# Attention stacks for head pairs on two halves of the array, in three buffers, projected two batches ahead

### Which function is being tuned?

```python
q = split_heads(query @ Wq + bq)          # query = layernorm(x)
k = split_heads(key @ Wk + bk)            # key = value = ctx
v = split_heads(value @ Wv + bv)
attn = jnp.einsum('bhqd,bhkd->bhqk', q, k) * SCALE
attn = jax.nn.softmax(attn, axis=-1)
x = jnp.einsum('bhqk,bhkd->bhqd', attn, v)
x = x.transpose(0, 2, 1, 3).reshape(B, Nq, C)
return x @ Wo + bo
...
x = x + _L0_xattn_ref(_layernorm(x, axis=-1), ctx_1024, ctx_1024, ...)
x = x + _L0_ffn_ref(_layernorm(x, axis=-1), ...)
```

### What was edited?

- `q_stack` and `k_stack` hold 8 blocks per side instead of 16 heads: a head uses 49 rows from row 0 or from row 64, by (head // 2) % 2, so that its products use one half of the array's rows. The zero rows, and what cleared them, are gone, and so is the DMA of zeros.
- The stacks and the values have three buffers instead of two; loads, k, q and v of batch i + 2 (LEAD) are done in iteration i, at the same steps as those of batch i + 1 before. There is one iteration more at the start.
- Each stack DMA is now two, one per side; so is each place_m. SyncE's order is otherwise the same.
- The weights' columns are permuted on the host to match the sides.
- The engines' programs are written out for all iterations instead of looping over the middle ten.

```diff
+    LEAD = 2
+    RING = 3
+    SIDES = 2
+    BLOCKS = HEADS // SIDES
-    qs = [sb(f"q_stack{p}", [P, HEADS, TOK], F32R) for p in range(2)]
-    ks = [sb(f"k_stack{p}", [P, HEADS, TOK], F32R) for p in range(2)]
+    qs = [sb(f"q_stack{p}", [P, BLOCKS, TOK], F32R) for p in range(RING)]
+    ks = [sb(f"k_stack{p}", [P, BLOCKS, TOK], F32R) for p in range(RING)]
...
-    BANKS = ({"attnT": -2, "k": 1, "v": 1, "oT1": -1},
-             {"proj": -2, "xT": 1, "q": 1, "oT0": -1},
+    BANKS = ({"attnT": -2, "k": LEAD, "v": LEAD, "oT1": -1},
+             {"proj": -2, "xT": LEAD, "q": LEAD, "oT0": -1},
...
+    def stacked(rows, b, h, depth):
+
+        base = 64 * (h // 2 % SIDES)
+        return rows[b % RING][base:base + depth, h // QUAD * 2 + h % 2, :]
...
-        def stack(par, name, natural, dst, part):
-
-            to = dst[par][part * HD:(part + 1) * HD]
-            sp.dma_start(to.bitcast(F32), natural[:].bitcast(F32)).then_inc(s[name], 16)
...
+        def stack(b, name, natural, dst, part):
+            for side in range(SIDES):
+                row = 64 * side + part * HD
+                sp.dma_start(dst[b % RING][row:row + HD].bitcast(F32),
+                             natural[:, side, :].bitcast(F32)).then_inc(s[name], 16)
+
+        def place_m(b, g):
             at_least(sp, s["m_row_done"], b, NQ, g + 1)
-            sp.dma_start(qs[(par + lag) % 2][M_ROW:M_ROW + 1, QUAD * g:QUAD * (g + 1), :].bitcast(F32),
-                         m_row[:, g, :].bitcast(F32)).then_inc(m_placed[g % 2], 16)
...
+            for side in range(SIDES):
+                row = 64 * side + M_ROW
+                sp.dma_start(qs[b % RING][row:row + 1, 2 * g:2 * g + 2, :].bitcast(F32),
+                             m_row[2 * side:2 * side + 2, g, :].bitcast(F32)).then_inc(m_placed[g], 16)
...
             if active(i):
-                place_m(i, par, 0, 0)
-                place_m(i, par, 0, 1)
...
-            if active(i + 1):
-                at_least(sp, s["scoresT_filled"], i - 1, HEADS, HEADS)
-                at_least(sp, s["k_lo_done"], i + 1, 1, 1)
-                stack(nxt, "k_stacked", k_hi, ks, 0)
-                stack(nxt, "k_stacked", k_lo, ks, 1)
-                stack(nxt, "k_stacked", k_hi, ks, 2)
-            if active(i + 1):
-                at_least(sp, s["q_lo_done"], i + 1, 1, 1)
-                stack(nxt, "q_stacked", q_hi, qs, 0)
-                stack(nxt, "q_stacked", q_hi, qs, 1)
-                stack(nxt, "q_stacked", q_lo, qs, 2)
-
-                sp.dma_start(qs[nxt][M_ROW:M_ROW + 1].bitcast(F32), zeros[:]).then_inc(s["q_stacked"], 16)
+                place_m(i, 0)
+                place_m(i, 1)
+            if active(i + LEAD):
+                b = i + LEAD
+                at_least(sp, s["scoresT_filled"], b - RING, HEADS, HEADS)
+                at_least(sp, s["k_lo_done"], b, 1, 1)
+                stack(b, "k_stacked", k_hi, ks, 0)
+                stack(b, "k_stacked", k_lo, ks, 1)
+                stack(b, "k_stacked", k_hi, ks, 2)
+                at_least(sp, s["q_lo_done"], b, 1, 1)
+                stack(b, "q_stacked", q_hi, qs, 0)
+                stack(b, "q_stacked", q_hi, qs, 1)
+                stack(b, "q_stacked", q_lo, qs, 2)
             if active(i - 2):
                 at_least(sp, s["xn2_done"], i - 2, 1, 1)
                 sp.dma_start(xn2_dram[i - 2], xn2[:]).then_inc(s["xn2_stored"], 16)
...
             if active(i):
-                place_m(i, par, 0, 2)
...
+                place_m(i, 2)
...
+        def wait_for_exp(b, h):
+            if h % QUAD == 0:
+                at_least(pe, m_placed[h // QUAD], b, M_DMAS, M_DMAS)
+            at_least(pe, s["exp_done"], b if h >= 2 else b - 1, HEADS, (h - 2) % HEADS + 1)
+
+        def wait_for_max(b, h):
             if h == 0:
...
+                at_least(pe, s["k_stacked"], b, STACK_DMAS, STACK_DMAS)
+                at_least(pe, s["q_stacked"], b, STACK_DMAS, STACK_DMAS)
+            at_least(pe, s["max_done"], b if h >= 2 else b - 1, HEADS, (h - 2) % HEADS + 1)
+
+        def score_for_exp(b, h, t):
+            return nc.tensor.matmul(st[:, h % 2, t * TOK:(t + 1) * TOK],
+                                    stacked(ks, b, h, M_ROW + 1)[:, t * P:(t + 1) * P],
+                                    stacked(qs, b, h, M_ROW + 1), start=True, stop=True)
```

More of the change, by code:

```diff
@@ L94, in attention_program @@
     bo_all = sb("bo_all", [P, D])
-    zeros = sb("zeros", [HEADS, TOK])
-    ones = sb("ones", [HEADS, TOK])
+    ones = sb("ones", [BLOCKS, TOK])
     x_rows = sb("x_rows", [P, QT, D])
@@ L108, in attention_program @@
     k_lo = sb("k_lo", [P, KC, TOK], F32R)
-    vals = [sb(f"values{p}", [P, QT, HEADS, 2 * HD]) for p in range(2)]
+    vals = [sb(f"values{p}", [P, QT, HEADS, 2 * HD]) for p in range(RING)]
     neg_max = sb("neg_max", [P, QT, HEADS])
@@ L146, in attention_program @@
         "xn_done x_res_done xn2_done").split()}
-    m_placed = [sem(f"a_m_placed{p}") for p in range(2)]
-    ones_placed = [sem(f"a_ones_placed{p}") for p in range(2)]
+    m_placed = [sem(f"a_m_placed{g}") for g in range(NQ)]
     WEIGHT_DMAS = 9 * 16
-    K_DMAS, Q_DMAS = 3 * 16, 4 * 16
+    STACK_DMAS = 3 * SIDES * 16
+    M_DMAS = SIDES * 16
     x_dram = io["x"].rearrange("b (t p) d -> b p t d", p=P)
@@ L158, in active @@
     def active(b):
-        return not isinstance(b, int) or 0 <= b < BATCH
-    def at(i, n):
-        return isinstance(i, int) and i == n
+        return 0 <= b < BATCH
     def at_least(eng, sem, b, per_row, nth):
@@ L169, in at_least @@
             eng.wait_ge(sem, b * per_row + nth)
+    ITERATIONS = range(-LEAD, BATCH + 3)
     EXP_LAG = 10
@@ L228, in iteration @@
[L228 to L232, removed]
+        sp.wait_ge(s["ones_set"], 1)
+        for p in range(RING):
+            for side in range(SIDES):
+                row = 64 * side + M_ROW
+                sp.dma_start(ks[p][row:row + 1].bitcast(F32), ones[:]).then_inc(s["ones_placed"], 16)
+        def stack(b, name, natural, dst, part):
[3 more added lines that the diff above has]
+                             natural[:, side, :].bitcast(F32)).then_inc(s[name], 16)
@@ new lines, in place_m @@
+        def place_m(b, g):
+            at_least(sp, s["m_row_done"], b, NQ, g + 1)
+            for side in range(SIDES):
+                row = 64 * side + M_ROW
+                sp.dma_start(qs[b % RING][row:row + 1, 2 * g:2 * g + 2, :].bitcast(F32),
+                             m_row[2 * side:2 * side + 2, g, :].bitcast(F32)).then_inc(m_placed[g], 16)
+        for i in ITERATIONS:
+            if active(i + LEAD + 1):
+                at_least(sp, s["xn_done"], i + LEAD, 1, 1)
+                sp.dma_start(x_rows[:], x_dram[i + LEAD + 1]).then_inc(s["x_in"], 16)
@@ L233, in iteration @@
             if active(i - 1):
[L234 to L237, removed]
+                place_m(i - 1, 3)
+            if active(i + LEAD + 1):
+                at_least(sp, s["ctxT_lo_done"], i + LEAD, 1, 1)
+                sp.dma_start(ctxT[:], ctx_dram[i + LEAD + 1]).then_inc(s["ctx_in"], 16)
             if active(i - 1):
@@ L271, in iteration @@
                 sp.dma_start(xn2_dram[i - 2], xn2[:]).then_inc(s["xn2_stored"], 16)
-            if at(i, BATCH):
+            if i == BATCH:
                 sp.wait_ge(s["scoresT_filled"], BATCH * HEADS)
@@ L277, in iteration @@
             if active(i):
-                place_m(i, par, 0, 2)
-        run(sp, iteration)
+                place_m(i, 2)
         sp.wait_ge(s["x2_stored"], 16 * BATCH)
@@ L329, in fill @@
             elif name == "k":
-                at_least(pe, s["v_saved"], i, 1, 1)
+                at_least(pe, s["v_saved"], b - 1, 1, 1)
                 at_least(pe, s["attnT_lo_done"], i - 2, 1, 1)
@@ L341, in fill @@
                 at_least(pe, s["x2_done"], i - 2, 1, 1)
+                at_least(pe, s["q_lo_done"], b - 1, 1, 1)
                 at_least(pe, s["xn_done"], b, 1, 1)
@@ L350, in fill @@
                     at_least(pe, s["x2_done"], i - 2, 1, 1)
-                    at_least(pe, s["q_lo_done"], i + 1, 1, 1)
+                    at_least(pe, s["q_lo_done"], i + LEAD, 1, 1)
                     at_least(pe, s["quad_saved"], b, NQ // 2, NQ // 2)
@@ L354, in fill @@
                     at_least(pe, s["attnT_lo_done"], i - 2, 1, 1)
-                    at_least(pe, s["v_saved"], i + 1, 1, 1)
+                    at_least(pe, s["v_saved"], i + LEAD, 1, 1)
                 for g in range(NQ):
@@ L391, in fill @@
                 last.then_inc(s["gate_filled"], 1)
-        def scores_for_max(i, par, h):
-            if h == 0:
[L396 to L419, removed]
@@ L421, in probs_times_values @@
-        def probs_times_values(b, par, g):
+        def wait_for_exp(b, h):
[3 more added lines that the diff above has]
+        def wait_for_max(b, h):
+            if h == 0:
+                if b == 0:
+                    pe.wait_ge(s["values_cleared"], 2 * RING)
```

(140 more changed lines are left out.)

12 lines of the change are left out of this document (1 added, 11 removed).

### Where does the old version spend its time?

The page is one execution under the profiler, slowest core; times in us unless marked ns, Lnnn a source line. Parts: engine busy times, 40 slices in busy tenths (PEclk is TensorE's granted clock), DMA queues, the critical chain, the costliest instruction groups (busy, mean ns, idle before and its releaser), DMA issues. The chain is left out here.

```text
span 1028.0 us, 21144 instructions
## 1 busy us (share of the span) xinstructions
PE 778.2 (76%) x5619; PEld 662.2 (64%) x5620; DVE 612.7 (60%) x1207; ACT 408.7 (40%) x844; POOL 412.2 (40%) x862
## 2 busy tenths in 40 slices
PE   2656796669666966697669401699999999999993
PEld 2545585558555755575557301688888888888883
DVE  4534564457445744574445199667777767767763
ACT  2234453345333533353336160543343344334331
POOL 6111331233123312331122384156666666666662
PEclk9678988898889888898889855599999999999998
DMA  5556634673467346744661590023333333333332
GB/s 126 70 78 73 102 77 82 84 112 67 80 84 112 67 77 86 110 69 75 83 84 46 202 360 5 17 43 52 57 57 52 57 54 55 52 57 52 57 53 26
DMA packets 60068, 81.01 MB, mean 79 GB/s; under 512 B 10880, under 2 KB 43296, under 8 KB 59904
## 3 DMA queue, kind: packets, MB, share of 16 engines
q1 hardware_dynamic: 46400, 61.67, 32.8%
q0 software_dynamic: 13632, 18.91, 11.9%
HBM read 37.01 MB, written 17.83 MB: 53 GB/s over the span
## 5 line engine op out<-in xcount | busy, mean ns | idle before, releaser
L581 DVE TENSOR_REDUCE neg_max<-scores 128x2 f32<-128x512 f32 x256 | 174.1, 688 | 240.6 <-PE scores L406 238.7
L483 ACT ACTIVATE probs<-scoresT 128x512 f32<-128x512 f32 x256 | 147.5, 592 | 245.2 <-PE scoresT L417 243.9
L406 PE MATMUL scores<-k_stack,q_stack 128*128 128x256 f32 x512 | 125.6, 332 | 147.4 <-DMA q_stack<-zeros 111.1
L406 PEld LDWEIGHTS scores<-k_stack,q_stack 128*128 128x128 f32 x512 | 89.7, 217 | 182.6 <-issue 170.9
L1048 POOL DMA_INDIRECT out_rows<-y,to_rows x71 | 115.1, 1621 | 78.3 <-POOL to_rows L1041 29.9
L683 POOL TENSOR_TENSOR norm<-mv,eps 128x2 f32<-128x2 f32 x32 | 6.2, 195 | 332.5 <-DVE mv L552 331.8
L417 PE MATMUL scoresT<-q_stack,k_stack 128*128 128x256 f32 x512 | 123.9, 328 | 0.5 <-ACT probs L483 0.5
L1150 DVE TENSOR_TENSOR gate_in<-hb_ps,b_all 128x512 f32<-128x512 f32 x71 | 49.1, 692 | 88.8 <-PE hb_ps L1066 88.0
L1115 ACT ACTIVATE y<-y_biased,weight 128x256 f32<-128x256 f32 x71 | 36.1, 509 | 163.1 <-DVE y_biased L1141 139.5
L1031 POOL DMA_INDIRECT rows<-token_rows,from_rows x71 | 73.4, 1034 | 58.7 <-POOL from_rows L1027 58.7
L417 PEld LDWEIGHTS scoresT<-q_stack,k_stack 128*128 128x128 f32 x512 | 88.6, 215 | 4.5 <-issue 0.7
(11 more groups left out here) (177 smaller groups left out, 1936.6 us busy)
## 6 DMA issues: line engine op xcount, KB each, us to landing
k_stack<-k_hi SPq DMA_DIRECT2D x32, 256.0 KB, 6.1
q_stack<-q_hi SPq DMA_DIRECT2D x32, 256.0 KB, 10.5
w_raw<-in_W1T SPq DMA_DIRECT2D x8, 1024.0 KB, 8.5
x_rows<-in_x SPq DMA_DIRECT2D x16, 256.0 KB, 8.7
ctxT<-in_ctxT SPq DMA_DIRECT2D x16, 256.0 KB, 2.8
k_stack<-k_lo SPq DMA_DIRECT2D x16, 256.0 KB, 6.0
q_stack<-q_lo SPq DMA_DIRECT2D x16, 256.0 KB, 12.2
x_again<-in_x SPq DMA_DIRECT2D x16, 256.0 KB, 2.9
```

The costliest lines, as they stand in the source:

```text
L406: last = nc.tensor.matmul(mx[:, h % 2, t * TOK:(t + 1) * TOK], qs[par][:, h, t * P:(t + 1) * P], ks[par][:, h, :], start=True, stop=True)
L483: nc.scalar.activation(probs[:, h % 8, :], st[:, h % 2, :], ACT.Exp).then_inc(s["exp_done"], 1)
L581: nc.vector.tensor_reduce(neg_max[:, :, h:h + 1], mx[:, h % 2, :].rearrange("p (t k) -> p t k", t=QT), AX.X, ALU.max, negate=True).then_in ...
```

### How long did it take before?

| what | before |
|---|---|
| median of 3 runs | 1029.17 us (1029.16 to 1029.2) |
| profiled execution, its span | 1028.0 us |
| TensorE busy (matmul) | 778.2 us, 76% |
| VectorE, ScalarE, GpSimd busy | 612.7, 408.7, 412.2 us |
| attention, from the start to about | 565 us |
| granted TensorE clock, 231 to 540 us | 0.81 to 0.85 of full |
| DMA bytes | 81.01 MB |
| median from issue to landing: x_rows load; ctxT load | 8.7 us; 2.8 us |
| the same: k_stack<-k_hi; q_stack<-q_hi; q_stack<-q_lo | 6.1; 10.5; 12.2 us |
| the same, from 282 to 349 us: q_stack<-zeros | 11.8 us |

### Faster or slower?

Run time went up by 2.6%.

The kernel after took 1056.2 us (median of 4 runs, 1050.25 to 1061.58) against 1029.16 us (1027.96 to 1029.2): ratio 1.0265, 95% interval 1.0219 to 1.0311. It is slower. The profiled executions have spans of 1059.6 and 1028.0 us.

The account below looks back on a forecast made before the run. TensorE was taken to set the attention's pace, except for one wait per batch. About 10 us over 14 batches, 8.5 and 2.5 in the last batch and 2 at the start made 23 us off: 1006 us, range 968 to 1022.

Parts of the forecast that it names:

- the wait moves and stays: Attention, each batch: the 8.46 us wait for stacks moves from step 0 to step 2, nearly as long.
- a row that overtakes the stacks: SyncE's queue: if the row of maxima overtook the stacks, time far below the range, near 890 us.
- the rest of the sum: Whole kernel: savings from batches, the last stall, slow clock and cleared stacks, 23 us off in sum.
- the shorter period: Attention: 0.7 us less per batch, about 10 us over 14 batches.
- one stall less: Last batch: no stacks written ahead of its predecessor's maxima, so one whole stall of 8.5 us goes.
- 2 for the start: Start of the kernel: cleared stacks save about 2 us.
- 2.5 us of slow clock: Last batch: about 2.5 us of slow clock goes with its stall.
- overlap of score products on the two halves and a later stretch of slow clock should about cancel: Attention's score products: gain from overlapping halves and loss from later slow clock about equal, so no net size.
- The way to the other side: SyncE's queue: doubled issues and smaller pieces lengthen the burst by 1.5 us or more per batch, about 1038 us; slower 0.12.

### Why was the prediction wrong?

The main cause of the slower time is TensorE's clock. The score products now contract 48 or 49 rows of the array instead of 128, and with them the granted clock stays at 1.2 GHz far longer: while TensorE was busy in the attention, the low clock cost 108.1 us instead of 44.4 (busy time x the missing share of the clock). This alone is +63.7 us, against 34.0 us of idle time saved and 1.4 us added to TensorE's work (busy time x the granted clock, 351.6 us before), which gives the 31 us or so between the two profiled spans (1059.6 and 1028.0). Narrowing the products alone, in the kernel before, raised the loss to 104.9 us and the time to 1108.9 us; widening them to 128 rows, in the kernel after (each product then sums two heads, so the output is another one), cut it to 37.4 us and the time from 1056.2 to 1005.5 us, below that of before.

- **Right: the wait moves and stays.** I said that the wait of 8.46 us for the stacks would turn into one of nearly that length two steps later, since the third row of maxima leaves SyncE's queue behind the stack data. The trace shows 6.85 us there. The 111 us that I gave for the old wait in all were those of 12 of the 16 batches; the page has 147.4 us before and 99.0 after, in 14 stalls. With the last two rows of maxima issued from ScalarE's queue the wait was halved (47.8 us) and the kernel took 994.5 us. The Trainium skill, "DMA: Bandwidth & Descriptors", section "Queues, rings and completion order", says that each DMA engine alternates between the queues that have work for it, a packet at a time. The run agrees as far as it goes: on its own queue the row no longer stands behind all the stack data, and it still takes 6.2 us from issue to TensorE's restart, while the stacks move. I had put 890 us on a row that overtakes the stacks: on its own queue it did so only in part, and the kernel took 994.5 us, or 937.1 with full-row products too.
- **Right in total, less so in its parts: the rest of the sum.** The sum had 10 us for the shorter period, 8.5 for one stall less and 2 for the start, 20.5 us, with 2.5 us of slow clock, and so 1006 us. The kernel after with full-row products has neither the halves' overlap nor the narrow products' clock loss; it saved 23.1 us of idle time and took 1005.5 us. That this agrees to 1 us is in part luck: the clock loss fell by 7.0 us and the work rose by 4.3; batches followed each other every 32.1 us instead of 34.06, where I had said 0.7 us less; and with the iteration more at the start the first value product came at 63.8 us instead of 50.8 (60.8 in the kernel after), where I had counted a gain of 2. The kernel after saved 34.0 us of idle time; part of that comes with the slower products, since narrowing them in the kernel before cut its idle time too, from 146.9 to 119.9 us.
- **Wrong: "overlap of score products on the two halves and a later stretch of slow clock should about cancel".** This is the step that failed. I took the low clock as a fixed stretch at each stall, 10 us of low clock in some 6 of which TensorE is busy, that would only come later. What the runs showed in its place: the slow clock cost 63.7 us more than before, and the overlap gave some 3 us of work against it. The stretch isn't fixed: after narrow products it was 10 us at some stalls and 20 or more at others (314 to 335 us in the trace), and it came in the last batch at 560 us with TensorE busy without a gap.
- **Missing: the price of changing the shape.** A full-row product that follows a narrow one, or the reverse, starts late. With both kinds of score products narrowed in the kernel before, this cost 43.6 us of work (395.2 against 351.6), 2.7 us per batch. In the kernel after, where the two halves work at once, the work is 353.0 us, and 355.9 with full rows: the halves earn the changes back, and what remained of their gain was 3 us, for a clock loss of 71. The Trainium skill, "TensorEngine Tiling (Array Packing)", section "Tiling Modes", states that a change of tiling mode drains TensorE. The trace agrees as far as a delay goes: twelve projection products and two changes take 2.29 us where the full-row kernel takes 1.91 for the same products.
- **The way to the other side that I named was not the one.** I had twice as many DMA issues lengthen the burst ahead of the row. From the first stack issue to the end of the stall it was 15.3 us in the batch shown, against 15.8 before. Neither the range to 1022 us nor this way to 1038 held a loss of clock.

That rows in use, and not the late starts, move the clock rests on two more runs: in the kernel before, with only the products for the exponentials narrowed, more was lost to late starts (work 417.6 us, with both kinds 395.2) and less to the clock (77.6 us, with both 104.9); with 96 rows in all score products nothing was lost to them (351.7 us), and the kernel was slower by 1.24% (0.73 to 1.74%), at 1039.8 us, with a granted clock of 0.838 to 0.848 instead of 0.867 to 0.869. The second is the weaker: in its one trace the clock loss rose only from 44.4 to 48.0 us. That neither the moved stall nor the programs without loops lower the clock rests on the widened run, which has both. How much each of the others (third buffer, no loops, one iteration more) brings by itself was not measured, and why fewer rows lower the clock stays open.

### What carries over to other kernels?

Before products are narrowed to a part of the array's rows, look whether TensorE is the engine that sets the pace and how its granted clock stands: here rows of zeros kept the clock up, and taking them away cost more than the packing gave. Count the changes between full and narrow products; that long runs of narrow ones would pay was not tried. Nor was a kernel that keeps the full rows, projects two batches ahead and gives the right output: the 937.1 us come from products that sum two heads. When a wait is moved by projecting ahead, follow the small transfer that shares the queue with the large ones: here it inherited four fifths of the wait, and a second queue gave 62 us back.

### What did the runs show of the hardware?

- With the same data and the same instructions, the rows that a matmul names change the granted clock: at 128 rows the clock loss was 44.4 us, at 96 rows 48.0 us in the profiled run (with the granted clock over the whole run at 0.848 instead of 0.869), at 48 and 49 rows 104.9 us. The rows left out added only zeros to the sums, so it isn't the values. The Trainium skill, "TensorE: Matmul & The Clock Gate", section "Part 1: The HAM clock gate (the "warmup" mystery)", ties the clock to how busy TensorE has been. Its rule agrees with the fall in each stall; the fall at 560 us, with 2.00 us busy in every 2.00, is not explained by busy time alone.
- Narrow products on the two halves start in pairs. In the kernel after, a product for the exponentials starts at 291.10 us and one for the maxima at 291.11, the next two at 291.22 and 291.23:

```profile
291.10 0.28 PE L361 MATMUL scoresT<-q_stack,k_stack 49*128 49x256 f32 x1
291.11 0.28 PE L366 MATMUL scores<-k_stack,q_stack 48*128 48x256 f32 x1
291.22 0.28 PE L361 MATMUL scoresT<-q_stack,k_stack 49*128 49x256 f32 x1
291.23 0.28 PE L366 MATMUL scores<-k_stack,q_stack 48*128 48x256 f32 x1
```

- The kernel after varies more from run to run (1050.25 to 1061.58 us, granted clock 0.814 to 0.830) than the kernel before (1027.96 to 1029.2 us; granted clock 0.867 to 0.871 in seven other runs of it): the slowest has the lowest granted clock, the fastest the highest.
